# Attention scores of a small vision transformer: stacked bfloat16 parts, or fp32 matmuls on 32-row groups of TensorE

**Trace summary.** One profiled execution on the slowest core, in us unless ns is written; L12 is line 12 of the kernel. 1 busy time (PEld: TensorE's weight loads), 2 busy tenths in 40 slices (PEclk: granted clock), 3 DMA queues, 4 the chain that ended last, 5 costly groups with the idle time before them and its releaser, 6 DMA issues.

```text
span 2853.6 us, 72037 instructions
## 1 busy us (share of the span) xinstructions
PE 2405.9 (84%) x25654; PEld 1758.4 (62%) x25654; DVE 2210.0 (77%) x5279; ACT 1551.3 (54%) x2689; POOL 703.4 (25%) x777
## 2 busy tenths in 40 slices
PE   3788888888888888888888888888888888888886
PEld 2456666666666666666666666666666666666665
DVE  6578788788788788788788788788788788787764
ACT  0456556556556556555556555555555555555643
POOL 1222222222222222222222222222222222222220
PEclk9799999999999999999999999999999999999998
DMA  7322322322322322322322322322321321331000
GB/s 155 72 45 63 72 48 59 72 49 58 72 52 56 72 54 53 72 56 51 72 58 50 72 61 47 72 62 45 72 66 41 72 67 42 71 69 41 4 6 7
DMA packets 204417, 166.18 MB, mean 58 GB/s; under 512 B 18006, under 2 KB 204366, under 8 KB 204366
## 3 DMA queue, kind: packets, MB, share of 16 engines
q1 hardware_dynamic: 204366, 165.49, 26.0%
HBM read 155.81 MB, written 9.63 MB: 58 GB/s over the span
## 4 chain that ended last, share of the span: by engine, by line
DVE 52%; PE 38%; issue 9%; DVEq 1%; ACT 1%; POOL 0%; ACTq 0%; POOLq 0%
DVE smax L1037 8%; PE psum L587 7%; PE psum L693 7%; PE psum L641 6%; DVE split L882 6%; DVE split L880 5%; PE psum L624 4%; DVE x L1002 4%; PE psum L696 3%; PE psum L609 3%; DVE normed L897 2%; DVE heads L888 2%; DVE qk_rest L871 2%; PE psum L722 2%; DVE nt L907 2%
## 5 line engine op out<-in xcount | busy, mean ns | idle before, releaser
L587 PE MATMUL psum<-ident,split 98*128 98x98 bf16 x6144 | 436.7, 234 | 262.5 <-DVE heads L888 243.9
L453 ACT ACTIVATE probs<-psum 98x784 f32<-98x784 f32 x768 | 609.4, 839 | 55.9 <-PE psum L609 51.1
L609 PE MATMUL psum<-heads 128*98 128x196 bf16 x4608 | 576.4, 255 | 42.7 <-ACT probs L453 26.4
L587 PEld LDWEIGHTS psum<-ident,split 98*128 98x128 bf16 x6144 | 392.2, 114 | 323.6 <-DVE heads L888 257.2
L436 POOL TENSOR_TENSOR split<-qk_rest,split 98x384 bf16<-98x384 f32 x256 | 235.1, 938 | 1394.6 <-DVE split L873 1394.6
L609 PEld LDWEIGHTS psum<-heads 128*98 128x98 bf16 x4608 | 398.3, 125 | 219.7 <-issue 122.6
L465 ACT COPY heads<-psum 128x784 bf16<-128x784 bf16 x384 | 315.7, 822 | 313.3 <-PE psum L587 313.3
L888 DVE COPY heads<-psum 128x784 bf16<-128x784 bf16 x384 | 216.5, 564 | 254.2 <-PE psum L587 240.0
L1037 DVE TENSOR_REDUCE smax<-psum 98x4 f32<-98x784 f32 x384 | 360.8, 968 | 30.1 <-PE psum L609 29.8
L624 PE MATMUL psum<-probs,values 128*32 128x196 f32 x6144 | 350.5, 348 | 1.1 <-ACT probs L453 1.1
L693 PE MATMUL psum<-w_two,x2T 96*98 96x384 f32 (+3 forms) x1024 | 303.3, 418 | 0.3 <-DVE smax L1037 0.3
(11 more groups left out here) (146 smaller groups left out, 3646.9 us busy)
## 6 DMA issues: line engine op xcount, KB each, us to landing
x_rows<-in_x_dram SPq DMA_DIRECT2D x768, 196.0 KB, 4.1
out_dram<-result SPq DMA_DIRECT2D x64, 147.0 KB
heads<-n_L_attn_qkv_weight_dram SPq DMA_DIRECT2D x1, 432.0 KB, 4.3
heads<-in_L_ffn_W_qkv_dram SPq DMA_DIRECT2D x1, 432.0 KB, 5.9
nat_b<-in_L_ffn_B_lora_dram SPq DMA_DIRECT2D x6, 48.0 KB, 4.0
nat_proj<-_L_attn_proj_weight_dram SPq DMA_DIRECT2D x1, 144.0 KB, 4.5
nat_proj<-in_L_ffn_W_proj_dram SPq DMA_DIRECT2D x1, 144.0 KB, 4.6
nat_a<-in_L_ffn_A_dram SPq DMA_DIRECT2D x1, 96.0 KB, 6.0
```

The lines of the kernel that those rows point to most:

```text
L453: nc.scalar.activation(probs[k][0:HALF, g % 2, 2 * (p % 2):2 * (p % 2) + 2, :], src, ACT.Exp, scale=SCALE).then_inc(exped[k], 1)
L587: mm = nc.tensor.transpose(to[:, at:at + HALF], split[k][:, 1 - a, s, 2 * u + h, :], ident16[0:HALF, 0:HALF])
L609: mm = nc.tensor.matmul(bank(S0 + 2 * (p % 2) + h)[0:HALF, s * TOK:s * TOK + TOK], hd[:, lhs, s * HALF:s * HALF + HALF], hd[:, 1 - lhs, :] ...
```

**Old kernel.**

- time, median of 3 runs (lowest to highest): 2858.14 us (2856.81 to 2858.46)
- the profiled execution: its time, its span: 2855.29 us, 2853.6 us
- busy: PE, PEld, DVE, ACT, POOL: 2405.9, 1758.4, 2210.0, 1551.3, 703.4 us
- chain that ended last, by engine: DVE 52%, PE 38%, issue 9%
- granted TensorE clock, mean: 0.931 of full speed

**Reference program.**

```python
pooled = x.reshape(Bb, Cc, n, K, n, K).sum(axis=(3, 5))          # 64 x 12 x 14 x 14
h = jnp.einsum('bcij,ce->bije', pooled, channel_weights)         # 64 x 196 x 192
# first attention, on layernorm(h); q and k get a layer norm in each head
q = _layer_norm(q) * SCALE
k = _layer_norm(k)
attn = jax.nn.softmax(jnp.einsum('bhnd,bhmd->bhnm', q, k), axis=-1)
h = h + (jnp.einsum('bhnm,bhmd->bhnd', attn, v) ...) @ proj_weight.T
# second attention, on layernorm(h); qkv = x W^T + b + the two best experts' LoRA
attn = jax.nn.softmax(jnp.einsum('bhqd,bhkd->bhqk', q, k) * scale, axis=-1)
h = h + (jnp.einsum('bhqk,bhkd->bhqd', attn, v) ...) @ W_proj.T + b_proj
```

**Patch.** The bfloat16 parts go, with the steps that make them (`1c`, `3c`, `1w`, `3w`, `1y`, `3y`, `1z`, `3z`, `4k`). Queries and keys are written as fp32 into `qk_pad`, each head in 32 columns of which 16 are used; one fp32 transpose turns four heads at once, and each head then lies in its own 32 rows of `qkT`. Scores are fp32 matmuls over 16 rows (17 with the maximum), the two heads of a pair in different 32-row groups and different PSUM banks. The maxima's reduction writes its negated result straight into the spare column of the queries in `qk_pad`, which are then transposed again into `qT_max`. All copies out of the transposes' banks are VectorE's, those of `4u` ScalarE's. All engines have a new order.

```diff
 ORDER = {
     "pe": """
-2t0 5a0 5a1 2t1 2t2 5a2 5a3 2t3 2t4 1p0 2t5 1p1 4t0 4t1 5e0 5a4 5a5 4t2 4t3 2a0 5e1 2a1 5g 2a2 4t4 4t5 2a3
-2e0 2a4 5n 2a5 4b0 3x 4b1 2e1 4b2 3g 5m 2g 4b3 4b4 5o 3d 4b5 2n 3q0 0s 3v0 4u0 4u1 3q1 2m 3v1 0p 4u2 2o
+1p0 1p1 2t0 2t1 5a0 5a1 2t2 4t0 5a2 5a3 4t1 4t2 5e0 2a0 2a1 5a4 5a5 5e1 4b0 4b1 5g 2a2 2a3 5n 3x 0s 4b2 4b3 3g
+2e0 5m 2a4 2a5 2e1 4b4 4b5 2g 3d 5o 4u0 4u1 3q0 3v0 2n 3q1 3v1 2m 0p 2o
 """.split(),
     "act": """
-2t0 5a0 5a1 2t2 5a2 5a3 2t4 1p0 1p1 4t0 5a4 5a5 4t2 2a0 2a1 5g 2a2 4t4 2a3 2a4 2a5 3x 3g 5m 2g 3d 1c 3q0 3v0
-4u0 4u1 3q1 2m 3v1 3c 4u2
+1p0 1p1 5a0 5a1 5a2 5a3 2a0 2a1 5a4 5a5 5g 2a2 2a3 3x 5m 3g 2a4 2a5 2g 3d 4u0 4u1 3q0 3v0 3q1 3v1 2m
 """.split(),
     "vec": """
-2t1 2t3 2t5 4t1 1s 4t3 1f 4t5 3l 5n 4b0 4b1 4b2 3g 4b3 4b4 4b5 5o 4k 2n 0r 1w 1z 0p 3w 2o 3z
+2t0 2t1 2t2 4t0 4t1 4t2 1s 1f 4b0 4b1 3l 5n 0r 4b2 4b3 3g 4b4 4b5 5o 2n 0p 2o
 """.split(),
     "pool": """
-2r 2v 5r 5v 4r 4v 1h 1y 3x 3y
+2r 2v 5r 5v 4r 4v 1h 3x
...
+        qk_flat = sb("qk_flat", [HALF, 2, 2, EMBED])
+        qk_pad = [sb(f"qk_pad{k}", [HALF, 2, 2, HEADS, 32]) for k in range(2)]
+        qkT = [sb(f"qkT{k}", [128, QUADS, 2, TOK]) for k in range(2)]
+        qT_max = sb("qT_max", [128, QUADS, TOK])
...
+            def turn_heads(k, i, b, g):
+
+                if g == 0:
+                    pe.wait_ge((scaled, qk2_copied)[k], (1, 2)[k] * (b + 1))
+                n = (g + k) % 2
+                t_banks[n].take(pe, i, [(qk_placed[k], QUADS, g + 1, (2, 4)[k])])
+                for a in range(2):
+                    for s in range(2):
+                        at = a * TOK + s * HALF
+                        mm = nc.tensor.transpose(bank(T0 + n)[:, at:at + HALF],
+                                                 qk_pad[k][:, a, s, 4 * g:4 * g + 4].rearrange("p h r -> p (h r)"),
+                                                 ident[0:HALF, 0:HALF])
                 mm.then_inc(turned[k], 1)
...
-            def pair_scores(k, i, p, lhs, done, read, stage):
+            def pair_scores(i, p, still, moving, depth, done, read, stage):
 
                 s_pairs[p % 2].take(pe, i, [(read, PAIRS, p + 1, stage)])
-                for h in range(2):
-                    for s in range(2):
-                        hd = heads[k][:, 2 * p + h]
+                for s in range(2):
+                    for h in range(2):
+                        r = 32 * (2 * (p % 2) + h)
                         mm = nc.tensor.matmul(bank(S0 + 2 * (p % 2) + h)[0:HALF, s * TOK:s * TOK + TOK],
-                                              hd[:, lhs, s * HALF:s * HALF + HALF], hd[:, 1 - lhs, :],
+                                              still[r:r + depth, s * HALF:s * HALF + HALF], moving[r:r + depth],
                                               start=True, stop=True)
                 mm.then_inc(done, 1)
...
+                if name[:2] == "5a":
+                    g = n // 2
+                    pe.wait_ge(max_placed, 2 * b + 1 + g // 2)
+                    pair_scores(i, n, qkT[1][:, g, 1], qT_max[:, g], HD + 1, scored[1], exped[1], 5)
...
-            def copy_heads(k, b, u):
-                dve.wait_ge(turned[k], PAIRS * b + u + 1)
-                heads_free(dve, k, b, u)
-                nc.vector.tensor_copy(heads[k][:, 2 * u:2 * u + 2].rearrange("p h a t -> p (h a t)"),
-                                      bank(T0 + u % 2).bitcast(BF16)[:, 0:4 * TOK]).then_inc(heads_vec[k], 1)
+            def place_heads(k, b, g):
+                dve.wait_ge(turned[k], QUADS * b + g + 1)
+                if not (isinstance(b, int) and b == 0):
+                    dve.wait_ge(scored[k], PAIRS * (b - 1) + 2 * g + 2)
+                nc.vector.tensor_copy(qkT[k][:, g], bank(T0 + (g + k) % 2)[:, 0:2 * TOK].rearrange("p (a t) -> p a t", a=2)
+                                      ).then_inc(qk_placed[k], 1)
...
-                    nc.vector.tensor_reduce(smax[:, 2 * n:2 * n + 2], src.rearrange("p n (s t) -> p n s t", s=2),
-                                            X, ALU.max).then_inc(max_taken, 1)
+                    nc.vector.tensor_reduce(qk_pad[1][:, 0, :, 2 * n:2 * n + 2, HD].rearrange("p s h -> p h s"),
+                                            src.rearrange("p n (s t) -> p n s t", s=2), X, ALU.max, negate=True
+                                            ).then_inc(max_taken, 1)
```

More of the change, by code:

```diff
@@ L27 @@
 PAIRS, QUADS = HEADS // 2, HEADS // 4
-PARTS = 8
-Q_PART = (0, 1, 2, 0, 1, 0)
-K_PART = (0, 1, 0, 1, 0, 2)
 POOL_SLOTS = ((0, 0), (12, 1), (32, 2), (64, 0), (76, 1), (96, 0))
@@ L38 @@
 RSQRT_GUESS = 0x5F3759DF
-ACT_COPIES = (0, 2, 4)
 ORDER = {
     "pe": """
-2t0 5a0 5a1 2t1 2t2 5a2 5a3 2t3 2t4 1p0 2t5 1p1 4t0 4t1 5e0 5a4 5a5 4t2 4t3 2a0 5e1 2a1 5g 2a2 4t4 4t5 2a3
-2e0 2a4 5n 2a5 4b0 3x 4b1 2e1 4b2 3g 5m 2g 4b3 4b4 5o 3d 4b5 2n 3q0 0s 3v0 4u0 4u1 3q1 2m 3v1 0p 4u2 2o
+1p0 1p1 2t0 2t1 5a0 5a1 2t2 4t0 5a2 5a3 4t1 4t2 5e0 2a0 2a1 5a4 5a5 5e1 4b0 4b1 5g 2a2 2a3 5n 3x 0s 4b2 4b3 3g
+2e0 5m 2a4 2a5 2e1 4b4 4b5 2g 3d 5o 4u0 4u1 3q0 3v0 2n 3q1 3v1 2m 0p 2o
 """.split(),
     "act": """
-2t0 5a0 5a1 2t2 5a2 5a3 2t4 1p0 1p1 4t0 5a4 5a5 4t2 2a0 2a1 5g 2a2 4t4 2a3 2a4 2a5 3x 3g 5m 2g 3d 1c 3q0 3v0
-4u0 4u1 3q1 2m 3v1 3c 4u2
+1p0 1p1 5a0 5a1 5a2 5a3 2a0 2a1 5a4 5a5 5g 2a2 2a3 3x 5m 3g 2a4 2a5 2g 3d 4u0 4u1 3q0 3v0 3q1 3v1 2m
 """.split(),
     "vec": """
-2t1 2t3 2t5 4t1 1s 4t3 1f 4t5 3l 5n 4b0 4b1 4b2 3g 4b3 4b4 4b5 5o 4k 2n 0r 1w 1z 0p 3w 2o 3z
+2t0 2t1 2t2 4t0 4t1 4t2 1s 1f 4b0 4b1 3l 5n 0r 4b2 4b3 3g 4b4 4b5 5o 2n 0p 2o
 """.split(),
     "pool": """
-2r 2v 5r 5v 4r 4v 1h 1y 3x 3y
+2r 2v 5r 5v 4r 4v 1h 3x
 """.split(),
@@ L125, in build @@
         ident = sb("ident", [128, 128])
-        ident16 = sb("ident16", [128, 128], BF16)
         part_sel = sb("part_sel", [ROWS, 2, 32])
@@ L155, in build @@
         pooled = sb("pooled", [128, TOK], BF16)
[L158 to L165, removed]
+        qk_flat = sb("qk_flat", [HALF, 2, 2, EMBED])
+        qk_pad = [sb(f"qk_pad{k}", [HALF, 2, 2, HEADS, 32]) for k in range(2)]
+        qkT = [sb(f"qkT{k}", [128, QUADS, 2, TOK]) for k in range(2)]
+        qT_max = sb("qT_max", [128, QUADS, TOK])
+        nat_qkv, nat_qkv2 = (sb(f"nat_qkv{n}", [96, 6, EMBED])[:] for n in range(2))
         values = [sb(f"values{k}", [128, 2, HEADS, 32]) for k in range(2)]
@@ L209, in build @@
         downT = sb("downT", [LORA, TOK])
-        smax = sb("smax", [HALF, HEADS, 2])
-        smax_rest = sb("smax_rest", [HALF, 2, HEADS])
-        max_parts = sb("max_parts", [HALF, 2, HEADS, 32], BF16)
         result = sb("result", [HALF, 2, EMBED])
@@ L237, in build @@
         scaled = sem("scaled")
[L238 to L242, removed]
         turned = [sem(f"turned{k}") for k in range(2)]
@@ L266, in build @@
         max_scored = sem("max_scored")
-        max_parts_ready = sem("max_parts_ready")
         max_turned = sem("max_turned")
@@ L270, in build @@
         stored = sem("stored")
-        heads_act = [sem(f"heads_act{k}") for k in range(2)]
-        heads_vec = [sem(f"heads_vec{k}") for k in range(2)]
+        qk_placed = [sem(f"qk_placed{k}") for k in range(2)]
         exped = [sem(f"exped{k}") for k in range(2)]
@@ L288, in build @@
         three_steps = Chain(sem("three_steps"), 6)
-        four_steps = Chain(sem("four_steps"), 3)
         five_steps = Chain(sem("five_steps"), 1)
@@ L298, in build @@
         block = ctx.enter_context(nc.Block())
[L300 to L310, removed]
         def iterations(eng, order, steps, banks=()):
@@ L427, in steps @@
                     gp.wait_ge(qk1_copied, 2 * b + 2)
[L428 to L437, removed]
+                    gp.wait_ge(turned[0], QUADS * b)
+                    nc.gpsimd.tensor_tensor(
+                        qk_pad[0][:].rearrange("p a s h r -> p (a s h) r")[:, :, 0:HD],
+                        qk_flat[:].rearrange("p a s (h d) -> p (a s h) d", d=HD),
+                        rs1[:, 0:LN1].unsqueeze(2).to_broadcast([HALF, 4 * HEADS, HD]), ALU.mult).then_inc(scaled, 1)
             gp.wait_ge(zeroed, 1)
@@ L476, in steps @@
                     act.wait_ge(first_proj, 2 * b + n + 1)
-                    act.wait_ge(rest_ready[0], b)
-                    nc.scalar.copy(qk_flat[0][:, :, n], qk_bank).then_inc(qk1_copied, 1)
+                    act.wait_ge(scaled, b)
+                    nc.scalar.copy(qk_flat[:, :, n], qk_bank).then_inc(qk1_copied, 1)
                     nc.scalar.activation(qk_sq[:, :, n], qk_bank, ACT.Square).then_inc(squared, 1)
@@ L494, in steps @@
                     act.wait_ge(second_qk_done, 2 * b + n + 1)
-                    act.wait_ge(rest_ready[1], b)
-                    nc.scalar.copy(qk_flat[1][:, :, n], qk_bank).then_inc(qk2_copied, 1)
+                    act.wait_ge(max_turned, 2 * b)
+                    nc.scalar.copy(qk_pad[1][:, :, n, :, 0:HD], qk_bank.rearrange("p a (h d) -> p a h d", d=HD)
+                                   ).then_inc(qk2_copied, 1)
                 if part == "v":
```

(96 more changed lines are left out.)

**After the run.** Run time went up by 30.2%.

The changed kernel takes 3764.59 us (median of 4 runs, 3695.80 to 3801.82) against 2857.56 us. The ratio is 1.302, 95% interval 1.287 to 1.316; it rests on the two shorter runs, since the two longer ones, over 1.5% above the shortest, count as slow. The profile is that of the longest, 3801.82 us. The mean granted clock goes from 0.692 in the shortest run to 0.663 in the longest, so the clock is low in every run.

What follows compares the result with a forecast made beforehand. TensorE was to set the pace: 36.2 to 39.4 us of work plus 2 to 3 us of waits, about 40.5 us an iteration; sixty-four of them and 70 us of start and end give 2660 us, range 2490 to 2870.

Steps and rivals of the forecast that it cites:

- VectorE would no longer set the pace: Per iteration, splitting, repeating and copying parts leave VectorE, which falls from 34.07 to some 22 us; TensorE sets the pace.
- row groups would overlap: In the fp32 score matmuls, two row groups overlap, adjacent pairs in part: 0.5 to 0.68 us a pair, 9 to 12.2 for 18.
- TensorE's work, at the full clock: TensorE's busy time in an iteration: 12.6 us go, fp32 transposes and scores come, from 37.2 to between 36.2 and 39.4 us.
- an fp32 matmul of 384 columns takes 0.65 us: Price of the score matmuls, taken from the profile before: 0.65 us for 384 columns, so 0.33 us for one of 196.
- The forecast's way to the slow side: Scores without row-group overlap, or serialised by fp32 weight loads: 18 pairs cost 23.6 us, kernel about 3300 us; chance of slower 0.20.
- The waits left: TensorE's remaining idle time after the change: 2 to 3 us in an iteration.
- The 3.85 us wait for the bfloat16 parts: TensorE's standstill for VectorE ahead of the transposes, 3.85 us in an iteration; the change was to take it away.

**Why the prediction was wrong.**

It forecast 2660 us, and the kernel took 3764.59. The main cause is TensorE's clock. The changed score matmuls work on 16 or 17 of 128 rows, and with them the mean granted clock is 0.663 against 0.931 before. With nothing changed but the rows that the score matmuls address, the added ones holding zeros, the changed kernel ran at 0.801 with two thirds of the pairs over 32 rows (3516.46 us). With all of them over 128 rows it ran at 0.957 (3762.74 us, although a pair then takes three times the time); there the overlap of row groups and the subtraction of the maxima went as well.

- **That VectorE would no longer set the pace: right.** Its busy time fell from 2210.0 to 1478.4 us, 23.1 us for an image where about 22 were forecast, and the chain of waits went from 52% VectorE to 73% TensorE.
- **That row groups would overlap: right, and more than forecast.** Two pairs cost 0.87 us at the full clock, 0.44 for a pair where 0.5 to 0.68 was forecast. Without overlap, with 128-row matmuls, two pairs took 2.73 us, 3.1 times as much. The Trainium skill (TensorE: Matmul & The Clock Gate, Part 3: Packing small matmuls — row/col tiling) gives a measured speedup of 3.07 times for four row tiles of 32 rows at 512 columns; this trace, with 16 or 17 rows and 196 columns, comes close to it.
- **TensorE's work, at the full clock: forecast too high, not too low.** The kernel with 128-row scores ran nearly at the full clock, and there everything but the scores took 3289.9 - 1157.2 - 575.1 = 1558 us. With 64 images of nine pairs of pairs at 0.87 us, 501 us, TensorE's work comes to about 2060 us, 32 us for an image, an estimate from two profiles; 36.2 to 39.4 was forecast, and the kernel before had 37.6 (at its own clock). With the changed kernel's idle time, 8.4 us for an image, that makes 40.6 us, against the 40.5 of the forecast: had the clock held and the idle time stayed as it is, the total would have come out right, but by luck, the work priced too high by about what the waits were priced too low.
- **The step that failed: every price was taken at the clock of the kernel before.** That an fp32 matmul of 384 columns takes 0.65 us, and so one of 196 columns 0.33, is true at the granted clock of 0.96 that stood in the row of that iteration, and the prediction has no term for a change of it. TensorE was busy 3261 us, about 1200 us more than the 2060 us of the full clock. That fits the clock: a mean of 0.663 is about 2560 us at the lower level, where work takes twice as long, so up to 1280 us are lost. The clock did not carry over to the changed kernel: it hung in part on the 128 rows of the bfloat16 scores, which the change removed. The forecast's way to the slow side, row groups that do not overlap, was the wrong one, though its time (3300 us) came nearer.
- **The waits left: missed.** Two to three microseconds in an iteration were forecast; TensorE idled 539 us in all, 8.4 for an image. The 3.85 us wait for the bfloat16 parts went, but a wait for the maxima (159.4 us in total) and a stop at the loop's head (99.8 us, 27 times) came. With these two taken away in great part, by a loop four iterations long and another order, the kernel took 3677.31 us (3665.10 to 3701.17, against 3695.80 to 3801.82), little or nothing less, and the clock stayed at 0.665. Stops are not what keeps it down: with full-row matmuls added to the changed kernel, TensorE was busy 23.92 of 24.00 us at a granted clock of 0.50.

The reverse holds too. In the kernel before, score matmuls cut to 16 rows, with the same instructions in the same order, lowered the clock to 0.841 and cost 185 us (3042.73 us). There the clock fell even in a stretch of 12 us in which TensorE's longest pause was 0.28 us.

The Trainium skill (TensorE: Matmul & The Clock Gate, Part 1: The HAM clock gate) says that a monitor sets the granted share of the clock "based on how busy the PE has been recently". Here busy in time was not enough, as the stretch of 23.92 of 24.00 us at 0.50 shows. The rows in use have to be read beside the busy share.

Still open is the rule by which the rows count. The 128-row matmuls added beside the 16-row ones did not raise the clock (0.667, and 4898.03 us). They also took away the overlap of neighbouring pairs, so that a pair of scores lasted twice as long (0.84 us in place of 0.44); the two effects were not tried apart. Nor did any kernel reach the clock of before while keeping the row groups: with all 18 pairs over 32 rows, fewer stops and no subtraction of the maxima it was 0.823 (3380.63 us).

**What to carry to other kernels.**

What held here, in one kernel: a change that lets small matmuls share the array by row groups cuts the time of each group and can cost the clock of the whole engine. Price TensorE's work at both levels of the granted clock, and ask which matmuls of the mix brought the clock back after a stop before taking them out. When TensorE is busier in time with fewer instructions, read the granted clock first, and the waits second. Zero rows up to the edge of the row group took no time of their own here (two pairs 0.86 us over 32 rows, 0.87 over 16) and brought the kernel to 3516.46 us, where its runs had taken 3695.80 to 3801.82; they are the first thing to try.

**What the runs showed of the hardware that was not expected.**

- The clock rose with the rows that the score matmuls address, even where the added rows hold zeros: 0.663 with 16 or 17 rows, 0.801 with 32 in two thirds of the pairs (the added rows zero). It was 0.957 with 128, where overlap and data changed too. In bfloat16 the cut from 128 to 16 rows took it from 0.931 to 0.841.
- Matmuls that fill the array can be paid for by the clock: scores that take three times as long at the full clock, and 3762.74 us, within the 3695.80 to 3801.82 us of the changed kernel.
- The clock can fall without a stop: in bfloat16 with 16-row scores it went to 0.50 while TensorE's longest pause was 0.28 us.
- The loop's head became a stop of up to 4.5 us in the changed kernel (27 times), and no such stop shows in the kernel before, with 4.51 MB of instruction traffic against 0.54 MB. A loop twice as long, with another order, had 13 such stops in place of 27 (52.5 us against 99.8). Why the kernel before, with more instructions, has none was not tried.
- The time of the changed kernel varied by 2.9% between runs (3695.80 to 3801.82 us), and the longer the run, the lower its clock (0.692 to 0.663); the kernel before stays within 0.1%.
